# A constant column in the second hypergraph product, mean squares as steps of their own, and new order lists

**Trace summary.** The page is one execution under the profiler, slowest core; times in us unless marked ns, Lnnn a source line. Parts: engine busy times, 40 slices in busy tenths (PEclk is TensorE's granted clock), DMA queues, the critical chain, the costliest instruction groups (busy, mean ns, idle before and its releaser), DMA issues.

```text
span 103.2 us, 2270 instructions; the slowest of 8 cores (102.0 to 103.2 us)
## 1 busy us (share of the span) xinstructions
PE 95.9 (93%) x656; PEld 87.0 (84%) x656; DVE 82.1 (80%) x393; ACT 72.0 (70%) x181; POOL 68.7 (67%) x91
## 2 busy tenths in 40 slices
PE   6986699999999999999999998999999999999960
PEld 6965488778788999999999986997999999999920
DVE  0052597899989989999999899988978957789990
ACT  4025285677549875799995999999989999991000
POOL 4011676587979999799948744550689596779810
PEclk9999999999999999999999999999999999999999
DMA  3999999610000000000000000000000000002025
GB/s 56 260 212 277 338 385 321 192 56 2 0 0 3 0 3 6 3 0 0 0 0 6 0 0 0 0 0 10 0 0 3 0 0 0 6 0 102 0 105 203
DMA packets 3728, 6.58 MB, mean 64 GB/s; under 512 B 514, under 2 KB 2050, under 8 KB 3716
## 3 DMA queue, kind: packets, MB, share of 16 engines
q1 hardware_dynamic: 3716, 6.44, 20.3%
HBM read 5.39 MB, written 1.05 MB: 62 GB/s over the span
## 4 chain that ended last, share of the span: by engine, by line
PE 79%; DMA 8%; DVE 4%; SPq 2%; issue 2%; ACT 1%; POOL 1%; DVEq 0%; ACTq 0%; POOLq 0%
PE psum L872 71%; PE psum L868 8%; DMA cols<-in_cols_dram 8%; DVE XA L676 1%; ACT H L445 1%; DVE H L671 1%; DVE hidden_lo L650 1%; POOL adm L382 1%; PE psum L1006 1%; SPq L265 0%; SPq L271 0%; SPq L263 0%; SPq L261 0%; SPq L269 0%; DVEq L94 0%
## 5 line engine op out<-in xcount | busy, mean ns | idle before, releaser
L323 POOL TENSOR_TENSOR rstd<-var,minus_half 128x2 f32<-128x2 f32 x16 | 11.5, 717 | 13.8 <-DVE var L623 13.7
L642 DVE TENSOR_TENSOR hT_lo<-psum,hT_hi 128x512 fp32r<-128x512 f32 x16 | 10.9, 679 | 1.3 <-ACT hT_hi L594 0.7
L445 ACT ACTIVATE H<-XA,nmr 128x256 f32<-128x256 f32 x16 | 7.3, 506 | 5.5 <-DVE nmr L629 5.3
L455 ACT ACTIVATE hT_hi<-psum 128x512 fp32r<-128x512 f32 x12 | 7.1, 593 | 4.4 <-PE psum L868 4.4
L872 PE MATMUL psum<-pw_lo,hidden_hi 128*128 128x258 f32 x32 | 9.7, 302 | 0.2 <-DVE hidden_lo L650 0.2
L872 PE MATMUL psum<-hT_lo,pw_hi 128*128 128x256 f32 x32 | 9.5, 296 | 0.0
L872 PE MATMUL psum<-pw_hi,hidden_lo 128*128 128x258 f32 x32 | 9.0, 283 | 0.0
L872 PE MATMUL psum<-pw_hi,hidden_hi 128*128 128x258 f32 x32 | 9.0, 282 | 0.0
L872 PE MATMUL psum<-hT_hi,pw_lo 128*128 128x256 f32 x32 | 9.0, 280 | 0.0
L872 PE MATMUL psum<-hT_hi,pw_hi 128*128 128x256 f32 x32 | 8.9, 279 | 0.0
L416 POOL TENSOR_TENSOR xb<-XB,rows 128x512 f32<-128x512 f32 x4 | 5.4, 1342 | 5.3 <-DVE XB L843 5.3
(11 more groups left out here) (170 smaller groups left out, 361.0 us busy)
## 6 DMA issues: line engine op xcount, KB each, us to landing
raw<-in_w_dram SPq DMA_DIRECT2D x2, 512.0 KB, 10.4
XA<-in_x_dram SPq DMA_DIRECT2D x3, 256.0 KB, 8.2
out_dram<-XA SPq DMA_DIRECT2D x3, 256.0 KB, 2.2
raw<-in_wqk_dram SPq DMA_DIRECT2D x1, 513.0 KB, 7.0
raw<-in_wqk_dram SPq DMA_DIRECT2D x1, 512.0 KB, 4.3
adjT<-in_adjT_dram SPq DMA_DIRECT2D x4, 128.0 KB, 8.2
wv<-in_wv_dram SPq DMA_DIRECT2D x2, 256.0 KB, 8.5
adj<-in_adj_dram SPq DMA_DIRECT2D x1, 512.0 KB, 11.8
```

The lines of the kernel that those rows point to most:

```text
L323: gp.tensor_tensor(rstd[g][:, :], var[g][:, :], minus_half[:, :], ALU.pow).then_inc(s_ln[g], 1)
L445: last = sc.activation(H[g][:, b, :], X[l][g][:, b, :], ACT.Relu, bias=nmr[g][:, b:b + 1])
L455: sc.activation(hT_hi[g][:, :, :, :], quarters(g, A), ACT.Copy).then_inc(s_hi[l], 1)
L642: v.tensor_tensor(hT_lo[g][:, :, :, :].rearrange("p c b n -> p (c b n)"), flat(g, A), hT_hi[g][:, :, :, :].bitcast(F32).rearrange("p c b n ...
```

**Old kernel.**

| what | value |
|---|---|
| time, median of 3 runs | 106.15 us (105.44 to 106.23) |
| the profiled execution | 105.0 us, span of its slowest core 103.2 us |
| spans of the 8 cores | 102.0 to 103.2 us |
| granted TensorE clock of the cores | 0.992 to 1.000 |
| TensorE matmul busy | 95.9 us (93%) |
| VectorE, ScalarE, GpSimd busy | 82.1, 72.0, 68.7 us |
| TensorE busy in stretches of the span | 9.0 us from 10 to 20 us, 75.3 us from 20 to 96 us, 3.7 us from 96 to 100 us |
| mean busy share of the DMA engines | 0.93 from 2.5 to 10 us, 0.98 from 10 to 20 us, 0.07 from 20 to 30 us |
| load of adj, issue to landing | 11.8 us |
| HBM read in the execution | 5.39 MB |

**Reference program.**

```python
def _layernorm(x): ...                      # mean and variance over the 256 features
h = relu(_layernorm(x)); x = x + softmax(mask * inv_scale * sum(q * (adj @ k)), axis=1) * v         # layer 0
h = relu(_layernorm(x)); x = x + normalised(adj * exp(query @ key.T)) @ value                      # layer 1
h = relu(_layernorm(x)); x = x + (exp(leaky(tanh(s_i + s_j))) * adj, normalised, * sum(adj)) @ h @ w   # layer 2
h = relu(_layernorm(x)); x = x + _L3_gnn_ref(h, adj, ...)                                          # layer 3

def _L3_gnn_ref(x, adj, W1, b1, gamma, beta, W2, b2):
    h = relu(hypergraph_conv(x, adj, W1, b1))          # 256 -> 512 features
    h = layer_norm(h, gamma, beta)                     # over the 512 features, DH
    y = hypergraph_conv(h, adj, W2, b2)                # 512 -> 256
    return y + x
```

**Change tried.**

1. The second extra column of the second product holds -1/DH^2 in place of 0, so that the product gives the row sum times -1/DH^2 as well. VectorE's small multiplication in `var_h`, which made that number, is gone, and the next operation reads it from PSUM.
2. The reading of the turned squares becomes a step of its own, `mean_sq_a` and `mean_sq_b`, which may run ahead of `var_h`.
3. For the last pair the turned squares go to the banks of pair 0, which TensorE may write once pair 0's outputs are made; `mean_sq` of that pair doesn't wait for the second product.
4. The order lists of all five engines are new. Below are the list of the loads in full, and of the others the lines of the end.

```diff
     "sync": """
-        wqk0 x_a x_b wqk1 adjT.0 cols wv0 x.1 mask_rows x.2 adjT.1 x.3 w2 rows adjT.2 wv1 adjT.3 w31 w32 adj
+        wqk0 x_a x_b wqk1 adjT.0 cols wv0 x.1 x.2 adjT.1 x.3 adjT.3 w2 rows wv1 adjT.2 w31 adj mask_rows w32
     """,
     "tensor": """
 ...
-        gather.2 first_0.1 turn_sq.0 turn_D.3 first_1.2 first_0.2 gather.3 second_b.1 second_a.1 first_0.3
-        turn_sq.1 first_1.3 scatter_a.0 second_b.2 scatter_b.0 turn_sq.2 second_a.2 second_a.3 turn_sq.3
-        second_b.3 scatter_a.1 scatter_b.1 scatter_b.2 scatter_a.2 scatter_a.3 scatter_b.3
+        gather.2 turn_sq.0 first_0.1 turn_D.3 first_0.2 first_1.2 second_b.1 gather.3 second_a.1 turn_sq.1
+        first_0.3 first_1.3 scatter_a.0 second_a.2 turn_sq.2 second_b.2 scatter_b.0 scatter_a.1 second_a.3
+        turn_sq.3 second_b.3 scatter_b.1 scatter_a.2 scatter_b.2 scatter_a.3 scatter_b.3
 ...
-        stats3.3 deg.3 lo3.2 aggr3.3 var_h_a.0 neg3.3 eps3.3 scaleG.3 lo_h_1.1 lo_h_0.1 z_a.0 var_h_b.0 lo3.3
-        lo_h_0.2 lo_h_1.2 var_h_a.1 z_b.0 var_h_b.1 out_a.0 lo_h_0.3 lo_h_1.3 var_h_b.2 out_b.0 z_b.1
-        var_h_a.2 z_a.1 z_b.2 var_h_a.3 z_a.2 var_h_b.3 out_a.1 out_b.1 z_a.3 z_b.3 out_b.2 out_a.2 out_a.3
+        deg.3 stats3.3 mean_sq_b.0 lo3.2 aggr3.3 lo_h_1.1 eps3.3 mean_sq_a.0 neg3.3 scaleG.3 lo_h_0.1
+        var_h_a.0 var_h_b.0 lo3.3 lo_h_1.2 mean_sq_b.1 z_a.0 z_b.0 mean_sq_a.1 lo_h_0.2 var_h_a.1 out_a.0
+        lo_h_0.3 var_h_b.1 lo_h_1.3 z_a.1 mean_sq_a.2 mean_sq_b.2 var_h_b.2 out_b.0 var_h_a.2 z_b.1 out_a.1
+        z_a.2 mean_sq_a.3 mean_sq_b.3 var_h_a.3 z_b.2 var_h_b.3 out_b.1 z_a.3 out_a.2 z_b.3 out_b.2 out_a.3
         out_b.3
 ...
@@ -122,6 +123,11 @@
         def own(g, b, first=0, n=BANK):
 
             return flat(g, (B if b == 0 else A) + first, n)
+
+
+        def turned_squares(g, b):
+
+            return own(0 if g == NG - 1 else g, b, D + 4, P)
 
 
         m1_bank = [flat(3 - c, B, D + 1) for c in range(C)]
@@ -516,7 +522,7 @@
 
                     act.wait_ge(s_consts, 1)
                     sc.activation(w32_p[0][:, :, D], ones[:, 0:K], ACT.Copy)
-                    sc.activation(w32_p[0][:, :, D + 1], ones[:, 0:K], ACT.Copy, scale=0.0)
+                    sc.activation(w32_p[0][:, :, D + 1], ones[:, 0:K], ACT.Copy, scale=-1.0 / (DH * DH))
                     for i in range(2):
                         sc.activation(w32_p[1][:, :, D + i], ones[:, 0:K], ACT.Copy, scale=0.0)
                     act.wait_ge(s_centred, 1)
@@ -650,16 +656,18 @@
                 v.tensor_tensor(hidden_lo[g % 2][:, half, :, :], hidden[g][:, half, :, :],
                                 hidden_hi[g % 2][:, half, :, :].bitcast(F32), ALU.subtract).then_inc(s_hid_lo[h], 1)
 
+            def hidden_mean_square(b, g):
+                if g < NG - 1:
+                    dve.wait_ge(s_z_mm[b], g + 1)
+                dve.wait_ge(s_sq_mm, g + 1)
+                v.tensor_scalar(hT[g][:, 0, b, :], turned_squares(g, b), 1.0 / DH, 0.0, ALU.mult, ALU.add,
+                                accum_out=mean_square[g][:, b:b + 1]).then_inc(s_lnh[g][b], 1)
+
             def hidden_variance(b, g):
 
-                minus_scaled = mv[g][:, b, 1:2]
                 dve.wait_ge(s_z_mm[b], g + 1)
-                dve.wait_ge(s_sq_mm, g + 1)
-                v.tensor_scalar(minus_scaled, own(g, b, D, 1), -1.0 / (DH * DH), None, ALU.mult)
-                v.tensor_scalar(hT[g][:, 0, b, :], own(g, b, DV + 2, P), 1.0 / DH, 0.0, ALU.mult, ALU.add,
-                                accum_out=mean_square[g][:, b:b + 1]).then_inc(s_lnh[g][b], 1)
                 dve.wait_ge(s_lnh[g][b], 1)
-                v.scalar_tensor_tensor(var[g][:, b:b + 1], own(g, b, D, 1), minus_scaled, mean_square[g][:, b:b + 1],
+                v.scalar_tensor_tensor(var[g][:, b:b + 1], own(g, b, D, 1), own(g, b, D + 1, 1), mean_square[g][:, b:b + 1],
                                        ALU.mult, ALU.add).then_inc(s_lnh[g][b], 1)
                 dve.wait_ge(s_lnh[g][b], 2)
                 v.tensor_scalar(var[g][:, b:b + 1], var[g][:, b:b + 1], 0.0, EPS, ALU.max, ALU.add).then_inc(s_lnh[g][b], 1)
@@ -849,6 +857,8 @@
                 if step == "lo3":
                     low_turned(3, g)
                 for b in range(PAIR):
+                    if step == f"mean_sq_{'ab'[b]}":
+                        hidden_mean_square(b, g)
                     if step == f"var_h_{'ab'[b]}":
                         hidden_variance(b, g)
                     if step == f"z_{'ab'[b]}":
@@ -964,8 +974,11 @@
                     pe.wait_ge(s_sqsum, 2 * g + 2)
                     for h in range(2):
                         pe.wait_ge(s_hid_lo[h], g + 1)
-                    for b in range(PAIR):
-                        last = turn(own(g, b, DV + 2, P), squares[g % 2][:, 0, b, :])
+                    if g == NG - 1:
+                        pe.wait_ge(s_out[0], 1)
+                        pe.wait_ge(s_out[1], 1)
+                    for b in range(PAIR):
+                        last = turn(turned_squares(g, b), squares[g % 2][:, 0, b, :])
                     last.then_inc(s_sq_mm, 1)
                 if step == "gram":
                     pe.wait_ge(s_bhas, g + 1)
```

More of the change, by code:

```diff
@@ L27 @@
         m0 turn0.0 m1 gather0.0 vecs project0_a.0 turn0.1 gather0.1 project0_b.0 project0_a.1 turn_w.0 turn0.2
-        turn0.3 project0_b.1 turn_soft.0 gather0.2 turn_w.1 gather0.3 gram.0 project0_a.2 turn_soft.1
-        project0_b.2 project0_a.3 turn_w.2 turn1.0 gram.1 project0_b.3 mix1.0 turn_soft.2 turn_w.3 values1a.0
-        turn1.1 scores1.0 values1b.0 mix1.1 turn_soft.3 values1a.1 average1.0 values1b.1 turn1.2 gram.2
+        project0_b.1 turn0.3 turn_soft.0 gather0.2 turn_w.1 gather0.3 gram.0 project0_a.2 turn_soft.1
@@ L31 @@
+        project0_b.2 project0_a.3 turn1.0 turn_w.2 gram.1 project0_b.3 mix1.0 turn_soft.2 turn_w.3 turn1.1
+        values1a.0 values1b.0 scores1.0 mix1.1 turn_soft.3 values1a.1 average1.0 values1b.1 turn1.2 gram.2
         scores1.1 bw2 mix1.2 average1.1 turn2.0 values1b.2 values1a.2 turn1.3 scores1.2 hidden2.0 gram.3
-        average1.2 turn_s.0 turn2.1 mix1.3 values1a.3 average2.0 values1b.3 scores1.3 turn2.2 hidden2.1
-        turn_D.0 average1.3 turn_s.1 hidden2.2 gather.0 turn_s.2 average2.1 turn2.3 first_0.0 first_1.0
+        average1.2 turn_s.0 mix1.3 turn2.1 values1a.3 average2.0 values1b.3 scores1.3 turn2.2 turn_D.0
@@ L34 @@
+        hidden2.1 average1.3 turn_s.1 hidden2.2 gather.0 turn_s.2 average2.1 turn2.3 first_0.0 first_1.0
         turn_D.1 hidden2.3 average2.2 turn_s.3 second_b.0 gather.1 second_a.0 turn_D.2 average2.3 first_1.1
-        gather.2 first_0.1 turn_sq.0 turn_D.3 first_1.2 first_0.2 gather.3 second_b.1 second_a.1 first_0.3
-        turn_sq.1 first_1.3 scatter_a.0 second_b.2 scatter_b.0 turn_sq.2 second_a.2 second_a.3 turn_sq.3
-        second_b.3 scatter_a.1 scatter_b.1 scatter_b.2 scatter_a.2 scatter_a.3 scatter_b.3
+        gather.2 turn_sq.0 first_0.1 turn_D.3 first_0.2 first_1.2 second_b.1 gather.3 second_a.1 turn_sq.1
@@ L38 @@
+        first_0.3 first_1.3 scatter_a.0 second_a.2 turn_sq.2 second_b.2 scatter_b.0 scatter_a.1 second_a.3
+        turn_sq.3 second_b.3 scatter_b.1 scatter_a.2 scatter_b.2 scatter_a.3 scatter_b.3
     """,
     "vector": """
-        stats0.0 aggr0.0 neg0.0 eps0.0 has.0 lo_m0 binv.0 lo0.0 stats0.1 aggr0.1 eps0.1 neg0.1 stats0.2 has.1
-        binv.1 aggr0.2 lo_m1 neg0.2 lo0.1 stats0.3 w0_a.0 aggr0.3 eps0.2 neg0.3 w0_b.0 out_vecs eps0.3 w0_a.1
-        wrow.0 wa prow.0 lo0.2 soft.0 w0_b.1 x1.0 wrow.1 stats1.0 aggr1.0 eps1.0 prow.1 lo0.3 has.2 soft.1
@@ L43 @@
[L43 to L47, removed]
@@ L48 @@
-        aggr2.3 a2.1 neg2.3 deg.1 lo3.0 x3.1 leaky.2 stats3.1 eps2.3 lo2.3 aggr3.1 eps3.1 a2.2 scaleG.1 neg3.1
-        lo_h_0.0 s2.3 lo_h_1.0 x3.2 leaky.3 stats3.2 deg.2 aggr3.2 a2.3 eps3.2 neg3.2 lo3.1 scaleG.2 x3.3
-        stats3.3 deg.3 lo3.2 aggr3.3 var_h_a.0 neg3.3 eps3.3 scaleG.3 lo_h_1.1 lo_h_0.1 z_a.0 var_h_b.0 lo3.3
-        lo_h_0.2 lo_h_1.2 var_h_a.1 z_b.0 var_h_b.1 out_a.0 lo_h_0.3 lo_h_1.3 var_h_b.2 out_b.0 z_b.1
-        var_h_a.2 z_a.1 z_b.2 var_h_a.3 z_a.2 var_h_b.3 out_a.1 out_b.1 z_a.3 z_b.3 out_b.2 out_a.2 out_a.3
+        stats0.0 aggr0.0 neg0.0 eps0.0 lo_m0 has.0 lo0.0 binv.0 stats0.1 aggr0.1 eps0.1 neg0.1 stats0.2 has.1
@@ new lines @@
+        stats0.3 aggr0.2 aggr0.3 w0_a.0 neg0.3 eps0.3 lo0.1 eps0.2 neg0.2 binv.1 w0_b.0 lo_m1 out_vecs w0_a.1
+        wrow.0 wa prow.0 lo0.2 soft.0 w0_b.1 x1.0 wrow.1 stats1.0 aggr1.0 eps1.0 prow.1 lo0.3 soft.1 shift1.0
+        x1.1 w0_a.2 stats1.1 w0_b.2 aggr1.1 has.2 eps1.1 wrow.2 lo1.0 w0_a.3 shift1.1 w0_b.3 prow.2 binv.2
+        has.3 soft.2 wrow.3 x1.2 lo1.1 stats1.2 aggr1.2 eps1.2 prow.3 binv.3 p1.0 soft.3 shift1.2 x1.3
+        stats1.3 x2.0 stats2.0 lo1.2 aggr1.3 aggr2.0 eps1.3 neg2.0 p1.1 deg.0 shift1.3 out_bw2 x2.1 lo2.0
@@ new lines @@
+        stats2.1 eps2.0 aggr2.1 lo1.3 p1.2 neg2.1 s2.0 asum x2.2 leaky.0 stats2.2 a2.0 eps2.1 aggr2.2 lo2.1
```

(22 more changed lines are left out.)

**Predicted.** TensorE was taken to bound the kernel from the twentieth to the ninety-sixth microsecond, busy 75.3 of 76 us. Tail -0.7 and loads +0.1 summed to -0.6 us: 105.5 us, 8 times in 10 between 104.1 and 107.0 us.

**Outcome.** Run time went up by 3.5%.

The changed kernel takes 109.5 us (median of 4 runs, 109.0 to 111.0) against 105.8 us before, a ratio of 1.035 with an interval of 1.024 to 1.045: slower. A run over 1.5% above the fastest of its kernel is left out of every ratio, here one of the four (111.0 us). The profiled execution took 109.04 us.

The account below looks back on a forecast made before the run.

Parts of the forecast that it names:

- The loads: Loads' stage: mask rows behind adj land near 22 us, needed at 20.49 us; VectorE's wait counted as +0.1 us.
- strongest way to the other side: Late mask rows stall VectorE, TensorE runs dry at first turned softmax: +0.8 us, 106.95 us; slower by over 1%: 0.24.
- TensorE's waits: TensorE's 1.1 us for normalised rows and 0.2 us for the last scatter; reordering may take or add, counted nothing.
- The tail: After the last second product: two steps off VectorE's stretch, 0.40 us, and one output fewer, 0.33 us; 0.7 us saved.

**Why the prediction was wrong.**

It was wrong in sign: it forecast 105.5 us in a range of 104.1 to 107.0 us, and the kernel took 109.5 us against 105.8 us. The main cause is the place of the mask rows in the list of loads. With only their 4 KB load moved back behind the second pair's x, the ratio to before fell from 1.035 to 1.015, and with only that load moved late in the kernel before, it rose to 1.024.

**The loads: right time, wrong price. This is the step that failed.** The prediction put the landing of the mask rows near 22 us, against a need at 20.49 us, and then counted 0.1 us on the ground that other transfers hide part of the wait and that 4 KB need few engines. They landed where the estimate had them: of the seven cores that waited, the first went on at 20.8 us and the last at 22.65 us. Nothing hid the wait. VectorE runs its list in order and stood 1.2 to 2.6 us, and TensorE, which is in order too and came to the first softmax row with nothing to do ahead of it, stood 1.2 to 2.5 us. On core 4, the slowest, the term counted as 0.1 us came to some 3.5 us: TensorE turned the first pair's softmax row 1.85 us later than before, and the second pair's 5.9 us behind it, where 4.2 us lie between the two with the mask rows early. The prediction's strongest way to the other side named this chain and priced it at 1.5 us at most, 106.95 us.

**What that price lacked: the clock.** Behind the pause the granted clock fell to 0.50, the 1.2 GHz level, on four of the eight cores, where TensorE had stood 1.6 to 2.5 us, and the first two softmax turns (TensorE turning the softmax rows of pairs 0 and 1) came 5.9 us apart instead of 4.05 to 4.25 us. With TensorE kept busy through the wait by matmuls whose result nothing reads, the clock stayed at 1.00 and the stretch was 4.1 to 4.3 us on all cores; from the first softmax turn to the end a core with the fallen clock takes 1.6 us more. The metric is the slowest core, so it pays the longest of eight waits and the clock on top.

**TensorE's waits: counted as nothing, in truth 0.9 us.** The prediction said that reordering may take and give alike. The new lists start a GpSimd addition of 1.27 us just ahead of a VectorE product with two inputs in SBUF, and the product took 1.39 to 1.45 us instead of 0.43 us. TensorE waited 0.6 us for it. With the addition held until the product was done, the stretch from the fourth and last softmax turn to the last second product fell by 0.87 us, and with the mask rows early as well the kernel was level with the kernel before (0.999, 0.994 to 1.004).

**The tail: half the size, and not a gain.** The prediction took 0.40 us for the scaled sum and the turned squares, 0.33 us for one output fewer, 0.7 us together, as VectorE was the limit there and both would count in full. The last output came only 0.38 us sooner behind the last second product (3.21 us where it was 3.59 us). The steps did leave: the last variance starts 0.40 us sooner. But with the new code and the old lists the end gained 0.17 us of these 0.40 us, and the new lists added 0.21 us in place of 0.33 us. From the start of the last variance to the last output the changed kernel takes 3.19 us where the kernel before took 3.17 us, with one output fewer. The chain that ends last showed VectorE alone there before; now 1.41 us of it are TensorE's last two scatters, for which the last output waits. So VectorE was no longer the only limit. And the output that left the end took its scatter along, which TensorE now does ahead of the last second product; a scatter holds it for 0.47 us (four took 1.89 us before). The sum missed that TensorE, the limit of the middle, pays for it. With both faults mended, the fourth softmax turn and the last output lie 62.4 us apart, as before (59.16 + 3.21 us against 58.85 + 3.60 us), so the new tail gave the kernel nothing. With the new code and the old lists the time did not move either (ratio 1.000, 0.996 to 1.004).

**The right part.** TensorE is busy nearly all of the time from 20 us on, with as many matmuls as before, and so a gain had to come from a small part of the span. The same fact makes such a kernel tender: with no slack on TensorE each new wait goes into the time in full.

**What to carry to other kernels.**

A load of 4 KB held VectorE up by 1.2 to 2.6 us on seven of eight cores when it stood behind megabytes in its queue, and on none when it stood ahead of them: order loads by when they are needed and not by size, and compare the landing with the need on the slowest of the cores, as landings spread by 2 us over eight cores that run the same program. Where the estimate says that an in-order engine will stand in front of a saturated TensorE, count the whole wait, and add the price of the clock that falls behind it. When order lists change, look at which GpSimd operations now start just ahead of a VectorE operation with two SBUF inputs: a shift of a few tenths of a microsecond tripled one, and what is moved out of the tail must be paid for by whichever engine limits the part it is moved to.

**What the runs showed of the hardware.**

A pause of 1.6 us on TensorE (core 5 of the changed kernel) had the clock fall to the 1.2 GHz level behind it, and a pause of 1.7 us on one core of the old kernel with late mask rows did not. So a pause of this size is paid for on some cores and in some executions only, with 1.6 us each time, and it makes the spans of eight equal cores differ. The overlap of VectorE and GpSimd is not shared evenly: the product that started 0.16 us behind the addition lost 0.96 us (1.39 against 0.43 us), and the addition that started 0.12 us behind the product lost 0.18 us (1.45 against 1.27 us). What each lost is nearly what the other still had to run, 1.11 us and 0.32 us, less some 0.15 us.
